# Attention over 16 sequences: half of an output projection in another window, queries from a split input and weight

## The diff under test

The second half of the output projection of sequence b-1 (`project(b - 1, 0)`) moves from window 0 of sequence b, where it stood after the transposes, to the end of window 1, and writes to a part of `ps_t` instead of `ring`. ScalarE's copy of it moves to window 2. VectorE's and GpSimd's work on the tail (the layer norm of the projection and the residual) moves by one window or more to follow. Queries are computed from x and the weight each split into a rounded part (fp32r) and a remainder: three fp32r matmuls take the place of each fp32 matmul. ScalarE writes the rounded x (`xh`) as a second activation, VectorE the remainder (`xl`); the weight is split once. The buffers are `xh`, `xl` (256 columns) and `wqh`, `wql` (1024 columns), all fp32r.

```diff
 # GpSimd, attend
+                            if w == 2 and within(b, 2):
+                                power(rs_x[slot], ve_x, "var_x", b + 2, "pow_x")
...
-                            if w == 1 and within(b, 2):
-                                power(rs_x[slot], ve_x, "var_x", b + 2, "pow_x")
-                            if w == 1 and later(b, 1):
+                            if w == 2 and later(b, 1):
                                 power(rs_o, ve_o, "var_o", b - 1, "pow_o")
-                            if w == 2 and later(b, 1):
-                                power(rs_o, ve_o, "var_p", b - 1, "pow_p")
+                            if w == 0 and later(b, 2):
+                                power(rs_o, ve_o, "var_p", b - 2, "pow_p")
 # VectorE
+                    def low_x(n):
+
+                        dve.wait_ge(q["ring_read"], n * 6 + 1)
+                        dve.tensor_tensor(xl[:], xf[:], xh[:].bitcast(F32), ALU.subtract).then_inc(q["x_split"], 1)
...
                             copy_turned(b, 2 * w + 1)
+                            if w == 0 and within(b, 1):
+                                low_x(b + 1)
                             if w == 0 and within(b, 2):
                                 feed_first(b + 2, slot)
-                            if w == 1 and later(b, 1):
+                            if w == 2 and later(b, 1):
                                 tail_first(dve, b - 1, 1 - slot)
                             for nb, nu in following[0:1]:
                                 invert(nb, nu)
                             if w == 0 and later(b, 2):
+                                tail_second(dve, b - 2, slot)
+                            if w == 1 and later(b, 2):
                                 tail_third(dve, b - 2, slot)
+                            if w == 2 and within(b, 2):
+                                normalise(b + 2, slot)
+                            for nb, nu in following[1:2]:
+                                invert(nb, nu)
                             if w == 1 and within(b, 2):
                                 feed_second(b + 2, slot)
-                            if w == 2 and within(b, 2):
-                                normalise(b + 2, slot)
-                            if w == 2 and later(b, 1):
-                                tail_second(dve, b - 1, 1 - slot)
-                            for nb, nu in following[1:2]:
-                                invert(nb, nu)
...
+                    dve.wait_ge(attn_loaded, 16 * 8)
+                    ch.link(dve.tensor_copy(wqh[:], wq[:]))
+                    ch.link(dve.tensor_tensor(wql[:], wq[:], wqh[:].bitcast(F32), ALU.subtract))
 # ScalarE
-                        act.activation(xf[:], ring[:, 0:W], ACT.Identity, scale=lng[:, 0:1], bias=lnb[:, 0:1]).then_inc(q["ring_read"], 1)
+                        act.activation(xf[:], ring[:, 0:W], ACT.Identity, scale=lng[:, 0:1], bias=lnb[:, 0:1])
+                        act.activation(xh[:], ring[:, 0:W], ACT.Identity, scale=lng[:, 0:1], bias=lnb[:, 0:1]).then_inc(q["ring_read"], 1)
...
-                        if later(n, 2):
-                            take_projection(n - 2, slot, 0)
                         act.activation(kt[slot][:], ring[:, W:2 * W], ACT.Copy)
...
                             take_out(b, w - 1)
+                            if w == 2 and later(b, 1):
+                                take_projection(b - 1, other, 0)
 # TensorE
+                        if c == 0:
+                            pe.wait_ge(q["x_split"], n + 1)
                         for j in range(2):
-                            last = pe.matmul(ring[:, j * W:(j + 1) * W], wq[:, (2 * c + j) * P:(2 * c + j + 1) * P], xf[:],
-                                             start=True, stop=True, skip_group_check=True)
+                            o, m = ring[:, j * W:(j + 1) * W], slice((2 * c + j) * P, (2 * c + j + 1) * P)
+                            pe.matmul(o, wqh[:, m], xl[:], start=True, stop=False, skip_group_check=True)
+                            pe.matmul(o, wql[:, m], xh[:], start=False, stop=False, skip_group_check=True)
+                            last = pe.matmul(o, wqh[:, m], xh[:], start=False, stop=True, skip_group_check=True)
...
+                        if u == 4 and later(b, 1):
+                            pe.wait_ge(q["proj_read"], b * 2)
...
-                        o = ring[:, W:W + D] if h == 1 else ring[:, D:W]
+                        o = ring[:, W:W + D] if h == 1 else ps_t[:, 512:512 + D]
...
                         if w == 0:
-                            if later(b, 1):
-                                if prep:
-                                    ring_free(b + 1, 1)
-                                else:
-                                    pe.wait_ge(q["proj_read"], b * 2 - 1)
-                                project(b - 1, 0)
                             if prep:
                                 keys(b + 1)
                         elif prep:
                             queries(b + 1, 2 * w - 1)
                         values(b, slot, 2 * w)
                         values(b, slot, 2 * w + 1)
+                        if w == 1 and later(b, 1):
+                            project(b - 1, 0)
```

More of the change, by code:

```diff
@@ L612, in program @@
             xf = sb("xf", W, F32, ph)
+            xh, xl = sb("xh", W, F32R, ph), sb("xl", W, F32R, ph)
+            wqh, wql = sb("wqh", HEADS * DH, F32R, ph), sb("wql", HEADS * DH, F32R, ph)
             qt = [sb(f"qt{i}", PAIRS * W, F32, ph) for i in range(2)]
@@ L652, in program @@
             bank_o = [ps_t[:, 512:512 + D], ps_o[:, 0:D]]
-            names = ["dve_done", "zb_ready", "mask_ready",
+            names = ["dve_done", "zb_ready", "mask_ready", "x_split",
                      "s_made", "max_ready", "exp_done", "rec_ready", "norm_ready", "t_made", "t_act", "t_dve", "pv_made", "o_read",
@@ L818, in _ @@
                     sequences(attend)(pool)
+                    power(rs_o, ve_o, "var_p", B - 2, "pow_p")
                 @block.vector
@@ L1004, in _ @@
                         33: [lambda: feed_second(1, 1)],
+                        34: [lambda: low_x(0)],
                         36: [lambda: normalise(1, 1)],
@@ L1011, in _ @@
                     sequences(attend)(dve)
+                    tail_second(dve, B - 2, 0)
                     tail_third(dve, B - 2, 0)
@@ L1059, in take_out @@
                             if later(b, 1):
-                                act.wait_ge(q["proj_made"], b * 2)
+                                act.wait_ge(q["proj_made"], b * 2 - 1)
                             act.activation(ot[:, 1024:1536], ps_o[:], ACT.Copy).then_inc(q["o_read"], 2)
                         else:
+                            if w == 1 and later(b, 1):
+                                act.wait_ge(q["proj_made"], b * 2)
                             for u in (2 * w, 2 * w + 1):
@@ L1070, in take_projection @@
                             act.wait_ge(q["tail_own"], b * TAIL - (TAIL + 4))
-                        c = W if h == 1 else D
-                        act.activation(ob[slot][:, h * D:(h + 1) * D], ring[:, c:c + D], ACT.Copy).then_inc(q["proj_read"], 1)
+                        o = ring[:, W:W + D] if h == 1 else ps_t[:, 512:512 + D]
+                        act.activation(ob[slot][:, h * D:(h + 1) * D], o, ACT.Copy).then_inc(q["proj_read"], 1)
                     def window(b, slot, w):
@@ L1099, in window @@
                                 take_queries(b + 1, other, 3)
-                        elif w == 0:
-                            take_projection(b - 1, other, 0)
                         for nb, nu in following[1:2]:
@@ L1329, in _ @@
                         34: [lambda: keys(0)],
-                        36: [lambda: queries(0, 0)],
+                        36: [lambda: pe.wait_ge(q["mask_ready"], 1), lambda: queries(0, 0)],
                         38: [lambda: queries(0, 1)],
@@ L1341, in _ @@
                     project(B - 1, 1)
-                    pe.wait_ge(q["proj_read"], B * 2 - 1)
                     project(B - 1, 0)
```

## The program it belongs to

```python
xn = _layernorm(x, ln_g, ln_b)
q = jnp.einsum('bnc,ec->bne', xn, w_q)
kv = jnp.einsum('bnc,ec->bne', xn, w_kv)
k, v = jnp.split(kv, 2, axis=-1)
...
q = q * (scale * sqs)
k = k * sqs
sim = jnp.einsum('bhid,bjd->bhij', q, k)
sim = jnp.where(causal_mask, max_neg, sim)
attn = jax.nn.softmax(sim.astype(jnp.float32), axis=-1).astype(sim.dtype)
out = jnp.einsum('bhij,bjd->bhid', attn, v)
out = out.transpose(0, 2, 1, 3).reshape(b, n, HEADS * DIM_HEAD)
out = jnp.einsum('bne,ce->bnc', out, w_out)
return _layernorm(out, lno_g, lno_b)
```

## Baseline

| | before |
|---|---|
| median of 3 runs (lowest, highest) | 1025.74 us (1022.21, 1028.58) |
| profiled execution, its own time | 1025.15 us |
| its span in the profile | 1023.4 us |
| TensorE busy, share of the span | 880.1 us, 86% |
| VectorE, ScalarE, GpSimd busy | 629.9, 518.4, 376.7 us |
| mean granted TensorE clock | 0.94 |
| one sequence in the middle, from one wait of TensorE for ScalarE's exponentials to the same wait of the next (502.91 to 532.47 us) | 29.56 us |
| all waits of TensorE's scores for ScalarE's exponentials | 19.9 us in 18 waits |

### Its profile

How to read it: one execution, slowest core, us unless ns; L and a number is a source line. 1 busy time by engine, 2 the same in 40 slices (tenths; PEclk the granted TensorE clock), 3 DMA queues, 4 the chain that set the end, 5 groups by cost and what they waited for, 6 DMA issues and landing times. The chain is left out here.

```text
span 1023.4 us, 19462 instructions
## 1 busy us (share of the span) xinstructions
PE 880.1 (86%) x5848; PEld 707.4 (69%) x5848; DVE 629.9 (62%) x1843; ACT 518.4 (51%) x1650; POOL 376.7 (37%) x710
## 2 busy tenths in 40 slices
PE   3683507989899999999999999999869999999996
PEld 1353406978867777777777777777648888888885
DVE  7797684435456676776666667665466655546533
ACT  2335102333477776777767677777633243332431
POOL 5105156011165666667665665654520000000000
PEclk9895557998999999999999999999879999999999
DMA  9100016665510000000000000000000000000000
GB/s 316 62 1 0 0 36 194 177 180 148 155 47 6 7 6 2 6 5 5 5 5 5 3 3 5 5 1 1 1 1 1 11 1 11 11 10 10 1 11 20
DMA packets 39713, 37.79 MB, mean 37 GB/s; under 512 B 4993, under 2 KB 31457, under 8 KB 39265
## 3 DMA queue, kind: packets, MB, share of 16 engines
q1 hardware_dynamic: 37600, 32.81, 10.7%
q0 software_dynamic: 2048, 4.20, 1.4%
HBM read 26.77 MB, written 10.22 MB: 36 GB/s over the span
## 5 line engine op out<-in xcount | busy, mean ns | idle before, releaser
L780 POOL TENSOR_SCALAR pb<-pb,rec 128x128 f32<-128x128 f32 (+1 forms) x512 | 218.6, 446 | 193.5 <-DVE rec L963 193.4
L1046 ACT ACTIVATE pb<-ps_s,neg 128x128 f32<-128x128 f32 (+1 forms) x512 | 208.8, 450 | 6.7 <-DVE neg L956 6.7
L956 DVE TENSOR_REDUCE neg<-ps_s 128x4 f32<-128x1024 f32 (+1 forms) x96 | 113.2, 1220 | 96.1 <-PE ps_s L1204 74.3
L1192 PE MATMUL ps_s<-kt,qt 64*128 64x128 f32 (+1 forms) x1024 | 107.2, 341 | 21.4 <-ACT pb L1046 19.9
L1046 ACT ACTIVATION_READ_ACCUMULATOR pb<-ps_s,neg 128x1 f32 x512 | 122.0, 238 | 0.0
L1192 PEld LDWEIGHTS ps_s<-kt,qt 64*128 64x128 f32 x1024 | 77.6, 186 | 59.2 <-issue 47.5
L1222 PE MATMUL ps_t<-ident,pb 128*128 128x128 f32 x768 | 104.2, 279 | 4.4 <-ACT ot L1065 2.3
L1222 PEld LDWEIGHTS ps_t<-ident,pb 128*128 128x128 f32 x768 | 85.8, 143 | 22.6 <-issue 10.8
L1397 POOL TENSOR_TENSOR rs_out<-ve_out,neg_half 128x4 f32<-128x4 f32 x8 | 8.1, 1006 | 224.8 <-DVE ve_out L1466 224.8
L1053 ACT ACTIVATE pt<-ps_t 128x1024 f32<-128x1024 f32 x48 | 49.2, 1024 | 81.8 <-PE ps_t L1222 81.8
L968 DVE COPY pt<-ps_t 128x1024 f32<-128x1024 f32 x48 | 58.5, 1218 | 17.0 <-PE ps_t L1222 17.0
(11 more groups left out here) (271 smaller groups left out, 1917.2 us busy)
## 6 DMA issues: line engine op xcount, KB each, us to landing
w1b<-in SPq DMA_DIRECT2D x46, 256.0 KB, 3.0
sorted_x<-zero SPq DMA_DIRECT2D x1, 2944.0 KB, 13.1
xin<-sorted_x SPq DMA_DIRECT2D x46, 64.0 KB, 2.6
sorted_y<-res SPq DMA_DIRECT2D x46, 64.0 KB, 2.7
xs<-in SPq DMA_DIRECT2D x4, 512.0 KB, 5.8
w<-in SPq DMA_DIRECT2D x1, 2048.0 KB, 18.2
w<-in SPq DMA_DIRECT2D x2, 1024.0 KB, 8.1
out<-xs SPq DMA_DIRECT2D x8, 256.0 KB, 2.3
```

The lines of the kernel that those rows point to most:

```text
L780: last = pool.tensor_scalar(v, v, rec[u % 2][:, j:j + 1], 1.0, ALU.mult, ALU.mult)
L956: dve.reduce_max(neg[u % 2][:, 0:heads], banks_of(u).rearrange("p (e k) -> p e k", e=heads), AX.X, negate=True).then_inc(q["max_ready"], 1)
L1046: last = act.activation(pb[u % 2][:, c], s[:, c], ACT.Exp, bias=neg[u % 2][:, j:j + 1], accum_out=tot[u % 2][:, j:j + 1])
L1192: pe.matmul(s[:, par * 512 + j * size:par * 512 + (j + 1) * size], qt[slot][m, p * W + rows:p * W + rows + P], kt[slot][m, 0:size], start= ...
```

## Measured

New time over old: 1.0255, so slower.

The changed kernel took 1051.38 us (median of 4 runs, 1047.95 to 1054.29) against 1024.86 us for the kernel before in the same comparison: a ratio of 1.0255, 95% interval 1.0206 to 1.0304. It is slower by 2.6%.

A forecast was written before the change was run, and what follows sets the result against it. The prediction took TensorE to set the pace in attention, with ScalarE nearly as late. Its window terms summed to about -0.2 to -0.3 us per sequence, some 4 us in all, giving 1021 us, range 1008 to 1032.

The forecast's parts named there:

- the third window: Third window of a sequence's attention stretch: predicted to save 0.2 to 0.3 us.
- the way to the slower side: VectorE's reordered tails, ahead of some reciprocals, delay GpSimd's scaling and the transposes by 0.5 us per sequence: about 1030 us.
- The first window: Taking 1.89 us of projection out of this window gains only some 0.4 us, because ScalarE's exponentials are nearly as late.
- The second window: Grows by 1.89 us of projection, less 1.12 of filled wait and 0.2 of cheaper queries: 0.5 us lost.
- the 23 us: Were TensorE the only limit, filled wait and cheaper queries would save about 1.5 us per sequence, 23 over fifteen.
- The queries: Three-pass query calls take about 0.83 us, or 0.72, instead of 0.87; four calls give back 0.2 to 0.6 per sequence.
- The sum: The three windows together: about -0.2 to -0.3 us per sequence, some 4 us in all.

## Afterwards

### Why the prediction was wrong

The forecast was 1021 us, in a range of 1008 to 1032; measured were 1051.38 us, slower than before by 26.5.

**What made the kernel slower.** The new order puts the last part of the tail (the layer norm of the projection and the residual) on VectorE ahead of the reciprocal of the eight-head unit 5. The power which that part needs (`rs_o`, made on GpSimd) stands behind two row gathers. VectorE waits 1.35 us for the power, its two scalings then take 1.89 us instead of 0.56 beside GpSimd's own, the reciprocal comes 2.1 us after the exponentials (546.22 against 544.10), and TensorE waits 1.69 us per sequence for the scaled tile. With nothing but that power put ahead of the gathers the kernel took 1032.59 us: 18.8 of the 26.5 us are the late power, wait and slowed scalings together. The new order on VectorE and GpSimd alone, with the projection in its old place and one fp32 matmul per block of queries, cost 15.7 us (1041.70 against 1026.01). In the changed kernel itself, a late sequence in which nothing is gathered took 29.69 us against 29.32 before, where the nine in the middle took 31.47 against 29.52.

**The step that failed** is the one on the third window, of which the forecast said that it "saves 0.2 to 0.3" us. From the start of its first transposes to those of the next window it took 8.31 us before (533.53 to 541.84) and 10.02 us after (545.86 to 555.88): 1.7 us more. With the power ahead of the gathers it takes 8.28 us, so even then only 0.03 us of the saving is seen. The forecast priced that window by TensorE's and ScalarE's own work. The tails' order was seen, as the way to the slower side, but sized at 0.5 us per sequence and about 1030 us, without following the power through GpSimd's queue: behind five microseconds of scaling, another power and two gathers.

**The first window.** Forecast was a gain of 0.4 us, since ScalarE's exponentials end only just in time and TensorE can't pull ahead of them. The mechanism held: of the 1.89 us taken out (517.15 to 519.04 before), a wait of 1.11 us for the exponentials and one of 0.56 us for the second copy of x took back 1.67. But nothing was left of the gain; the stretch from first transposes to first transposes took 11.54 us before and 11.68 after. Without the second copy (one fp32 matmul per block of queries, and the power ahead of the gathers) it was 11.26 us, 0.28 less than before. The forecast let that copy replace ScalarE's copy of the projection. But the projection's copy ran later, behind eight exponentials, while the new one stands ahead of them and of the bank that the keys need.

**The second window.** Forecast were 0.5 us lost, as the half projection adds 1.89 us and fills a wait of 1.12; it took 9.61 us before and 9.89 after, 0.28 lost. With fp32 queries and the power ahead of the gathers it was 10.19 us, 0.58 lost: the half projection adds more than the wait that it fills.

**The wait was not filled, it moved.** Scores waited for exponentials for 12.4 us in 11 waits before (400 to 760 us of the span) and for 12.9 us in 12 waits after. This part of the forecast was right: TensorE alone is the wrong limit, and the 23 us that it would give did not come.

**The queries.** Forecast 0.72 to 0.83 us per call of six passes; it is 0.71 (537.61 to 538.32), against 0.87 before. The split of the queries alone, with all else as before, cost 1.6 us in all (1027.59 against 1026.01), near the nothing that was forecast. Of the Trainium skill's page "FP8 and Floating Point Precision", section "TensorE Precision Notes", comes the count of four passes for a true fp32 product; an estimate by that page, three passes in place of four, is 0.65 us per call; the trace shows 0.71.

**The sum.** The forecast added its three windows (0.4 us gained, 0.5 lost, 0.2 to 0.3 saved) up to -0.2 to -0.3 us per sequence, some 4 us in all. These terms give -0.1 to -0.2 us, 1.5 to 3 us over fifteen sequences; the slip is small beside the miss. With the power ahead of the gathers the three windows measured +0.32 together (29.84 against 29.52 us, mean of nine), and in the changed kernel +1.95. So even with the power early the change doesn't pay: 1032.59 us with the split, 1030.64 without, against 1026.01 and 1025.51.

What stays open: how the 18.8 us divide between the 1.35 us wait and the 1.33 us by which the scalings were slowed, since the early power removed both at once. With the power moved behind one more group of GpSimd's scalings, VectorE waited 3.17 us for it, 1.82 longer, but the scalings took 0.60 us and the reciprocal came only 0.54 us later; so both take part. Open too is why the split adds 8.5 us beside the late power (1051.38 against 1042.86) and 1.6 us alone.

### What to carry to other kernels

When work is moved to fill one engine's wait, follow what has to move after it through the in-order queues of the small helpers: a power of 0.7 us, queued behind gathers that nobody waits for and needed ahead of a reciprocal that everybody waits for, cost 18.8 us, where all the rest of the change cost 6.6. Here ScalarE was within half a microsecond of TensorE, so most of the work taken from TensorE's window showed up as a wait there; a change that shortens both chains was not tried. Before calling a reordering free, list for each short instruction on the way to the critical engine what now stands ahead of it, and what that waits for in turn.

### What the runs showed of the hardware

**VectorE's scaling is held by GpSimd's.** VectorE's pair of `tensor_scalar` (128x128 f32, SBUF to SBUF) took 1.89 us when started 0.05 us after the first of four GpSimd `tensor_scalar`. It took 0.56 to 0.60 us where no scaling of GpSimd was running when it started. The first of the pair had most of it: 1.43 us, against 0.54 us for the second and some 0.3 us for one alone. Two narrow timelines of the changed kernel, VectorE over GpSimd:

```profile
542.50 1.43 DVE L573 TENSOR_SCALAR ob<-ob,mv_o,rs_o 128x128 f32<-128x128 f32 x1 [1.35 <-POOL rs_o L773]
```

```profile
542.45 0.94 POOL L782 TENSOR_SCALAR pb<-pb,rec 128x256 f32<-128x256 f32 x2
```

The first of the pair spans three of GpSimd's scalings, the two shown and one more; GpSimd's are not slowed (0.46 us each). Over nine sequences the scalings of `ob` were 22.0 us busy in the changed kernel and 10.3 us with the power early. The Trainium skill's page "SBUF — State Buffer", section "Who interferes with whom", says that the two engines share a port pair as an exclusive lock, and that with a VectorE instruction in a 2-port mode whoever comes first holds it for a whole instruction. The trace agrees that the late one is held up, but for longer than the one GpSimd instruction it had met. The overlap does not always cost this much: in the kernel before, such a pair started 0.19 us after the first of four GpSimd scalings (509.47 against 509.28) and took 0.88 us. What makes the difference is not shown.

**Behind some waits of 2.3 us TensorE's clock fell.** With GpSimd's power moved behind its scaling of unit 4, TensorE waited 2.25 us for GpSimd in the third window. In five of the nine sequences between 406.01 and 700.42 us the granted clock then fell from 2.4 to 1.2 GHz; behind the same waits at 428.69 and 494.14 it did not, so the wait's length alone does not decide. One fall, by stretch; the columns are the stretch, its length, the busy time of TensorE, its weight loads, VectorE, ScalarE and GpSimd (with the number of instructions), the clock as a share of 2.4 GHz, and the DMA engines' share and GB/s:

```profile
524.00:526.00 2.00, 0.03 (x1) 0.00 (x0) 1.76 (x6) 0.60 (x1) 2.00 (x7) 1.00 0.00 0
526.00:527.00 1.00, 0.72 (x5) 0.73 (x6) 1.00 (x2) 0.62 (x3) 0.81 (x2) 0.78 0.00 0
527.00:528.00 1.00, 1.00 (x6) 1.00 (x5) 0.40 (x1) 1.00 (x5) 0.00 (x0) 0.50 0.00 0
528.00:529.00 1.00, 1.00 (x7) 0.99 (x5) 0.95 (x1) 0.32 (x2) 0.00 (x0) 0.50 0.00 0
529.00:530.00 1.00, 1.00 (x6) 0.53 (x6) 0.85 (x5) 0.68 (x2) 0.00 (x0) 0.52 0.00 0
530.00:531.00 1.00, 1.00 (x10) 0.42 (x6) 0.80 (x5) 1.00 (x5) 0.45 (x1) 1.00 0.00 0
```

Sequences with such a fall took 33.3 us (503.54 to 536.82), those without 32.1 us (471.42 to 503.54): 1.2 us each. The mean clock of 33 us stretches with a fall is 0.95. In the changed kernel, whose waits of 1.7 us are shorter, the clock stays at 1.00 from 401.79 to 684.98 us. The Trainium skill's page "TensorE: Matmul & The Clock Gate", section "What's actually happening", has the same two levels and has them follow the engine's activity. The trace agrees as far as it goes: the falls came behind the longer waits, in some sequences and not in others.
